# A context lag of two, and outputs finished in the expert blocks, in a two-layer mixture-of-experts transformer

### Which function is being tuned?

```python
# layer 0: one head of 1024
q, k, v = split(x @ W_qkv.T)                       # no causal mask
x = layernorm(x + softmax(q @ k.T / 32) @ v @ W_out.T)
# 8 experts, top 2 of softmax(router logits + 0.1 * language weights)
x = layernorm(x + sum_k top_p[k] * (gelu(x @ w1[e_k] + b1[e_k]) @ w2[e_k] + b2[e_k]))
# layer 1: 16 heads of 64, causal
q, k, v = split(x @ W_attn + b_attn)
x = layernorm(x + causal_softmax(q @ k.T / 8) @ v @ W_proj + b_proj)
# 8 experts, top 1: w = the largest softmax probability
x = layernorm(x + w * (gelu(x @ W1[e] + b1[e]) @ W2[e] + b2[e]))
```

### What does the change do?

1. Attention 1: `pe_av` runs two steps behind `pe_p2` and no longer one; ScalarE's and VectorE's normalisation of a group moves with it.
2. Attention 0: the fourth 512-column slice of tile i's scores is computed after the transposes of tile i-1.
3. Output projection: the residual is added on TensorE, as a matmul of the identity with the residual rows into the same bank; VectorE takes statistics from PSUM, and ScalarE normalises from PSUM. A bank is free again when ScalarE has normalised it.
4. Experts 1: each scattered row now carries four more bf16 columns, which hold the token's number and its softmax sum. Each block scales, adds the residual, normalises, and scatters its rows straight to the output (`pool_out`, one after the other). The `yg` table, the gathers behind it and the closing combination are gone from layer 1. Rows are gathered into four buffers, one block earlier.
5. Both gates: the row tables raise their semaphore before the weight tables are computed.

```diff
+def pe_scores0(m, E, i, ns):
+    if i > 0 and ns % 2 == 0:
+        E.wait_ge(s["a0_e"], 2 * (i - 1) + ns // 2 + 1)
+    for dc in range(DC):
+        t = E.matmul(m.bank(ns), m.yT(dc, i * 128, 128), m.xT(dc, ns * 512, 512), ...)
+    t.then_inc(s["a0_s"], 1)
 def pe_attn0(m, E):
         if i < NT:
-            for ns in range(4):
...
+            for ns in range(3):
+                pe_scores0(m, E, i, ns)
...
                 t.then_inc(s["a0_t"], 1)
+        if i < NT:
+            pe_scores0(m, E, i, 3)
+        if 0 <= j < NT:
 def pe_attn1(m, E):
-    for sx in range(len(STEPS) + 1):
+    for sx in range(len(STEPS) + 2):
...
-        if sx > 0:
-            pe_av(m, E, sx - 1)
+        if sx >= 2:
+            pe_av(m, E, sx - 2)
 def pe_proj1(m, E):
                 if i >= 2:
-                    E.wait_ge(s["pj_ev"], 2 * (i - 2) + hf + 1)
+                    E.wait_ge(s["g1_lnx"], i - 1)
...
+                E.matmul(bk, m.idb[:, :], m.Xp(i)[:, hf * 512: hf * 512 + 512], start=False, stop=False)
 def dve_meta(m, E, own, f):
-    own.inc(E.tensor_copy(m.B2I[:, 0:NB], eb))
+    E.tensor_copy(m.B2I[:, 0:NB], eb).then_inc(s[gk + "meta"], 1)
...
+    if f == "f1":
+        return
 def dve_attn1(m, E, own):
-        if sx - 2 in LASTSTEP:
-            dve_norm1(m, E, LASTSTEP.index(sx - 2))
+        if sx - 3 in LASTSTEP:
+            dve_norm1(m, E, LASTSTEP.index(sx - 3))
 def dve_proj1(m, E, own):
-            for h in range(2):
-                E.wait_ge(s["pj_mm"], 2 * i + h + 1)
-                E.tensor_tensor(r[:, h * 512:(h + 1) * 512], m.bank(2 * (i % 2) + h),
-                                m.Xp(i)[:, h * 512:(h + 1) * 512], ALU.add).then_inc(s["pj_ev"], 1)
-            dve_ln(m, E, own, "g1_lnx", i, r).then_inc(s["g1_lns"], 1)
+            E.wait_ge(s["pj_mm"], 2 * i + 2)
+            dve_ln(m, E, own, "g1_lnx", i, m.pj(i)).then_inc(s["g1_lns"], 1)
-def dve_comb1(m, E, own):
...
+def dve_ffn1(m, E, own):
+    dve_b1(m, E, own, f, 0)
+    dve_xgT(m, E, f, 0)
+    for b in range(NB):
+        E.wait_ge(s["f1_b2"], 16 * (b + 1))
+        for st in range(2):
+            x = m.xn(b, st)
+            own.inc(E.tensor_copy(m.CI[:, 2 * b + st: 2 * b + st + 1], x[:, D:D + 2].bitcast(I32)))
+            own.step(E.reciprocal(m.rs[:, st:st + 1], x[:, D + 2:XC].bitcast(F32)))
+            E.scalar_tensor_tensor(m.xb(st), m.b2(), m.rs[:, st:st + 1], x[:, 0:D], ALU.mult,
+                                   ALU.add).then_inc(s["f1_xb"], 1)
+        if b + 1 < NB:
+            dve_b1(m, E, own, f, b + 1)
+            dve_xgT(m, E, f, b + 1)
...
+        for st in range(2):
+            for hf in range(2):
+                E.scalar_tensor_tensor(m.yo(b, st)[:, hf * 512:(hf + 1) * 512], m.acc2(st, hf), m.rs[:, st:st + 1],
+                                       m.xb(st)[:, hf * 512:(hf + 1) * 512], ALU.mult, ALU.add).then_inc(s["f1_yv"], 1)
+        for st in range(2):
+            dve_ln(m, E, own, "f1_cx", 2 * b + st, m.yo(b, st)).then_inc(s["f1_cs"], 1)
-def act_comb1(m, E, ao):
...
+def act_ffn1(m, E, ao):
+    for b in range(NB):
+        for hc in range(HC):
+            E.activation(m.hT(hc), m.acc1(n), AF.Gelu, bias=m.b1(b, hc), scale=1.0).then_inc(s["f1_ge"], 1)
+        if b >= 1:
+            act_out(m, E, ao, b - 1)          # act_ln of the two tiles, in place
+        if b + 1 < NB:
+            E.activation(m.ex[:, 0:1], m.cst[:, C_EPS:C_EPS + 1], AF.Gelu)
+    act_out(m, E, ao, NB - 1)
+def pool_out(m, E, d, b, st):
+    n = 2 * b + st
+    E.wait_ge(s["f1_cx"], n + 1)
+    if n >= 1:
+        E.wait_ge(s["f1_ys"], 16 * n)
+    E.indirect_dma_start(d["x_out"], bass.IndirectOffsetOnAxis(ap=m.CI[:, n:n + 1], axis=0), m.yo(b, st),
+                         None).then_inc(s["f1_ys"], 16)
 def pool_ffn1(m, E, d):
     for b in range(1, NB):
         for k in range(2):
             E.wait_ge(s["f1_h"], (b - 1) * HC + 4 * (k + 1))
             pool_w(m, E, f, "w1", k, d["w1c"], m.WI[:, 2 * b + k: 2 * b + k + 1], bound)
+        E.wait_ge(s["f1_xb"], 2 * b)
+        pool_b2(m, E, d, f, b)
+        if b + 1 < NB:
+            pool_rows(m, E, d, b + 1)
         E.wait_ge(s["f1_y"], (b - 1) * HC + 4)
         pool_w(m, E, f, "w2", 0, d["w2c"], m.WI[:, 2 * b: 2 * b + 1], bound)
-        if b + 1 < NB:
-            E.wait_ge(s["f1_tr"], 2 * b + 2)
-            pool_xg(m, E, d, f, b + 1)
+        if b >= 2:
+            pool_out(m, E, d, b - 2, 0)
         E.wait_ge(s["f1_y"], b * HC)
         pool_w(m, E, f, "w2", 1, d["w2c"], m.WI[:, 2 * b + 1: 2 * b + 2], bound)
-        E.wait_ge(s["f1_yv"], 4 * b)
-        pool_b2(m, E, d, f, b)
+        if b >= 2:
+            pool_out(m, E, d, b - 2, 1)
+    for b in range(NB - 2, NB):
+        for st in range(2):
+            pool_out(m, E, d, b, st)
```

More of the change, by code:

```diff
@@ L33 @@
 UCOLS = 18432
+XC = D + 4
 C_IOTA = 0
@@ L56 @@
     + [f + n for f in ("f0_", "f1_")
-       for n in ("xg", "tr", "xc", "h", "ge", "y", "yv", "ys0", "ys1", "bs", "b2", "cs", "cx")]
-    + ["f0_ct", "f0_ctc", "yg0", "yg1", "yg2", "yg3"]
+       for n in ("tr", "xc", "h", "ge", "y", "yv", "bs", "b2", "cs", "cx")]
+    + ["f0_xg", "f1_xg0", "f1_xg1", "f1_xb", "f0_ys0", "f0_ys1", "f1_ys"] + ["f0_ct", "f0_ctc", "yg0", "yg1", "yg2", "yg3"]
     + ["f0_w1_%d" % i for i in range(8)] + ["f0_w2_%d" % i for i in range(8)]
@@ L260, in Xp, with pj, xrow, rowsum @@
                 else self.W[:, 32768 + (tt - 8) * D: 32768 + (tt - 7) * D])
-    def rp(self, i):
-        return self.Uf(9216 + (i % 2) * 2048, D)
+    def pj(self, i):
+        return self.PS_A[:, (i % 2) * 1024:(i % 2 + 1) * 1024]
     def xpT(self, i):
         return self.U[:, 13312 + (i % 2) * 1024: 14336 + (i % 2) * 1024]
+    def xrow(self, tt):
+        return self.X[:, tt * XC:(tt + 1) * XC]
+    def rowsum(self, tt):
+        return self.X[:, tt * XC + D + 2:(tt + 1) * XC].bitcast(F32)
+    def xn(self, b, st):
+        o = (2 * (b % 2) + st) * XC
+        return self.W[:, o:o + XC]
+    def xb(self, st):
+        return self.W[:, 4608 + st * 2048: 6656 + st * 2048].bitcast(F32)
+    def yo(self, b, st):
+        o = 8704 + (2 * (b % 4) + st) * 2048
+        return self.W[:, o:o + 2048].bitcast(F32)
     def wk1(self, dc, c0, w):
@@ L489, in pe_xtr @@
     s = m.s
-    E.wait_ge(s[f + "_xg"], 32 * (b + 1))
+    if f == "f0":
+        E.wait_ge(s["f0_xg"], 32 * (b + 1))
+    else:
+        E.wait_ge(s["f1_xg%d" % (b % 2)], 32 * (b // 2 + 1))
     if b > 0:
@@ L680, in pe_proj1 @@
                 if i >= 2:
-                    E.wait_ge(s["pj_ev"], 2 * (i - 2) + hf + 1)
+                    E.wait_ge(s["g1_lnx"], i - 1)
+                if i == 0 and hf == 0:
+                    E.wait_ge(s["x2"], 16 * (NT + 2))
                 bk = m.bank(2 * (i % 2) + hf)
@@ L1035, in dve_attn1 @@
     n = P1_V
-    for sx in range(len(STEPS) + 2):
+    for sx in range(len(STEPS) + 3):
         if sx < len(STEPS):
@@ L1071, in dve_proj1 @@
             dve_rank(m, E, own, "g1_", i - 4, 1)
-def dve_comb1(m, E, own):
+def dve_ffn1(m, E, own):
     s = m.s
[L1076 to L1084, removed]
+    f = "f1"
+    HC, NB = FF[f]["HC"], FF[f]["NB"]
+    dve_b1(m, E, own, f, 0)
[11 more added lines that the diff above has]
+            dve_xgT(m, E, f, b + 1)
+        E.wait_ge(s["f1_xb"], 2 * (b + 1))
+        E.wait_ge(s["f1_y"], (b + 1) * HC)
+        if b >= 4:
+            E.wait_ge(s["f1_ys"], 32 * (b - 3))
+        for st in range(2):
+            for hf in range(2):
+                E.scalar_tensor_tensor(m.yo(b, st)[:, hf * 512:(hf + 1) * 512], m.acc2(st, hf), m.rs[:, st:st + 1],
+                                       m.xb(st)[:, hf * 512:(hf + 1) * 512], ALU.mult,
+                                       ALU.add).then_inc(s["f1_yv"], 1)
+        for st in range(2):
+            E.wait_ge(s["f1_yv"], 4 * b + 2 * st + 2)
+            dve_ln(m, E, own, "f1_cx", 2 * b + st, m.yo(b, st)).then_inc(s["f1_cs"], 1)
+            E.wait_ge(s["f1_cs"], 2 * b + st + 1)
 def dve_program(m, E):
@@ L1241, in act_attn1 @@
             t.then_inc(s["p2_e"], 1)
-        if sx > 0 and sx - 1 in LASTSTEP:
-            u = LASTSTEP.index(sx - 1)
-            E.wait_ge(s["av_s"], sx)
+        if sx - 2 in LASTSTEP:
+            u = LASTSTEP.index(sx - 2)
+            E.wait_ge(s["av_s"], sx - 1)
             if u >= 2:
@@ L1268, in act_proj1, with act_out @@
             E.activation(m.ex[:, :], m.z[:, :], AF.Exp, bias=m.nm4[:, 0:1], scale=1.0,
-                         accum_out=m.dd[:, t:t + 1]).then_inc(s["g1_gxd"], 1)
-def act_comb1(m, E, ao):
-    s = m.s
[L1274 to L1277, removed]
+                         accum_out=m.rowsum(t)).then_inc(s["g1_gxd"], 1)
+def act_out(m, E, ao, b):
+    for st in range(2):
+        t = 2 * b + st
+        E.wait_ge(m.s["f1_cs"], t + 1)
+        act_ln(m, E, ao, t, m.yo(b, st), m.yo(b, st)).then_inc(m.s["f1_cx"], 1)
+def act_ffn1(m, E, ao):
+    s = m.s
+    f = "f1"
+    HC, NB = FF[f]["HC"], FF[f]["NB"]
+    for b in range(NB):
```

(44 more changed lines are left out.)

38 lines of the change are left out of this document (20 added, 18 removed).

### What does the profiler show before the change?

One profiled execution on the slowest core, in us unless ns is written; L12 is line 12 of the kernel. 1 busy time (PEld: TensorE's weight loads), 2 busy tenths in 40 slices (PEclk: granted clock), 3 DMA queues, 4 the chain that ended last, 5 costly groups with the idle time before them and its releaser, 6 DMA issues.

```text
span 3103.4 us, 49655 instructions; the slowest of 8 cores (3050.3 to 3103.4 us)
## 1 busy us (share of the span) xinstructions
PE 2691.9 (87%) x17328; PEld 1531.8 (49%) x17328; DVE 987.2 (32%) x2236; ACT 1111.6 (36%) x2038; POOL 710.1 (23%) x751
## 2 busy tenths in 40 slices
PE   6999993999999999999999994988888887758880
PEld 2444442665665666656656652433343333345550
DVE  1225563000001001001001005336888882742226
ACT  1113441221322322322313214624777776522114
POOL 4000113333333333333333313300000000133331
PEclk9999996999999999999999996999999999979995
DMA  9974997799659938667481118415656552139756
GB/s 149 331 191 75 137 142 153 143 178 212 137 95 187 219 72 153 147 117 183 78 201 49 28 36 235 121 28 86 110 96 116 98 82 69 38 111 288 246 168 217
DMA packets 126092, 428.39 MB, mean 138 GB/s; under 512 B 52232, under 2 KB 52248, under 8 KB 101792
## 3 DMA queue, kind: packets, MB, share of 16 engines
q0 software_dynamic: 102288, 351.57, 55.9%
q1 hardware_dynamic: 23568, 73.64, 7.0%
HBM read 1029.46 MB, written 148.90 MB: 380 GB/s over the span
## 4 chain that ended last, share of the span: by engine, by line
PE 77%; DMA 6%; issue 5%; DVE 5%; ACT 5%; POOL 1%; another core or an unknown queue 1%; DVEq 0%; ACTq 0%; POOLq 0%; SPq 0%
PE PS_A L516 23%; PE PS_T L531 12%; PE PS_V L531 12%; PE PS_A L443 4%; PE PS_V L648 3%; PE PS_A L610 3%; DMA W<-w2c_d,WI 3%; ACT W L1236 2%; PE PS_V L467 2%; PE PS_A L383 2%; PE PS_T L573 2%; PE PS_A L403 2%; PE PS_V L573 2%; PE PS_V L479 2%; PE PS_A L630 1%
## 5 line engine op out<-in xcount | busy, mean ns | idle before, releaser
L1177 ACT ACTIVATE U<-PS_A,b1s 128x256 bf16<-128x256 f32 x856 | 404.9, 473 | 1146.2 <-PE PS_A L516 1101.5
L516 PE MATMUL PS_A<-U,W 128*128 128x256 bf16 x6848 | 771.1, 274 | 26.3 <-ACT U L1177 13.8
L516 PEld LDWEIGHTS PS_A<-U,W 128*128 128x128 bf16 x6848 | 621.2, 98 | 178.4 <-issue 37.2
L531 PE MATMUL PS_T<-W,U 128*128 128x512 bf16 x1712 | 512.6, 381 | 18.4 <-DMA W<-w2c_d,WI 12.0
L531 PE MATMUL PS_V<-W,U 128*128 128x512 bf16 x1712 | 512.4, 381 | 0.0
L1327 POOL DMA_INDIRECT W<-l_w,WI x316 | 312.9, 990 | 696.3 <-PE PS_A L516 390.4
L1010 DVE TENSOR_REDUCE OH<-PS_A 128x1 f32<-128x512 f32 (+3 forms) x640 | 368.5, 608 | 136.1 <-PE PS_A L613 82.6
L947 DVE COPY U<-PS_A 128x1024 bf16<-128x1024 bf16 x76 | 49.2, 687 | 1028.1 <-PE PS_A L495 1027.9
L531 PEld LDWEIGHTS PS_V<-W,U 128*128 128x128 bf16 x1712 | 168.2, 98 | 204.4 <-issue 4.2
L531 PEld LDWEIGHTS PS_T<-W,U 128*128 128x128 bf16 x1712 | 166.3, 98 | 207.9 <-issue 24.8
L610 PE MATMUL PS_A<-W,X 128*128 128x512 bf16 (+3 forms) x640 | 217.9, 347 | 42.3 <-DVE OH L1010 37.5
(11 more groups left out here) (258 smaller groups left out, 2694.2 us busy)
## 6 DMA issues: line engine op xcount, KB each, us to landing
yg_d<-U SPq DMA_DIRECT2D x76, 512.0 KB
xs_d<-W POOLq DMA_DIRECT2D x16, 2048.0 KB, 79.2
w2t_d<-l_w POOLq DMA_DIRECT2D x8, 2048.0 KB, 56.4
w1c_d<-l_w POOLq DMA_DIRECT2D x8, 2048.0 KB, 18.2
w2c_d<-l_w POOLq DMA_DIRECT2D x8, 2048.0 KB, 18.4
W<-l_w POOLq DMA_DIRECT2D x8, 1024.0 KB
U<-x_in SPq DMA_DIRECT2D x16, 512.0 KB, 22.8
X<-W SPq DMA_DIRECT2D x32, 256.0 KB, 5.2
```

The lines of the kernel that those rows point to most:

```text
L516: t = E.matmul(m.acc1(n), m.w1(f, k)[:, w0:w0 + 128], m.xgT()[:, dc, :], start=(dc == 0), stop=(dc == DC - 1))
L531: t = E.matmul(m.acc2(st, hf), m.hT(hc)[:, st * 128:(st + 1) * 128], m.w2(f, k)[:, w0:w0 + 512], start=(hc == 0), stop=(hc == HC - 1))
L1177: E.activation(m.hT(hc), m.acc1(n), AF.Gelu, bias=m.b1(b, hc), scale=1.0).then_inc(s[f + "_ge"], 1)
```

### What were the times without the change?

| | us |
|---|---|
| median of 3 runs | 3129.64 (3114.63, 3129.64, 3288.3) |
| the profiled execution, its time | 3104.93 |
| the profiled execution, its span on the slowest core | 3103.4 |
| spans of the 8 cores | 3050.3 to 3103.4 |
| TensorE busy | 2691.9 (87%) |
| ScalarE busy | 1111.6 (36%) |
| VectorE busy | 987.2 (32%) |
| GpSimd busy | 710.1 (23%) |

### What did the forecast say?

Four stretches were taken as bound differently, by TensorE's waits, VectorE's maxima and chain, and the closing tail: minus 12, 27, 11, 4 and 65 us, plus 10, is minus 109; from 3105 to 3115 this gave 3005 us, range 2975 to 3045.

### What happened to the run time?

Run time went down by 1.4%.

The changed kernel takes 3078.81 us (median of 4 runs, 3067.87 to 3265.61), the kernel before 3122.47 us on the same footing. The ratio of the two is 0.9859, with a 95% interval of 0.9809 to 0.9908: 1.4% faster, some 44 us, where 110 us were forecast. 3078.8 us lies above the range of 2975 to 3045 us.

A forecast was written before the change was run, and what follows sets the result against it.

The forecast's parts named there:

- the charge for the expert blocks of layer 1: Experts 1: two normalisations with table switches per block, a third transfer kind and a scatter wait on GpSimd, plus 10 us.
- attention 1: Second attention: a lag of two covers TensorE's 40.1 us wait for the exponential, not all regained, minus 27 us.
- attention 0: First attention: the last score slice covers TensorE's 14.0 us of waits for VectorE's copy, minus 12 us; with its gate minus 14.
- VectorE's maxima become the limit: Second attention: VectorE, already busy 67.0 of 78 us, limits the gain from the lag of two to 27 us.
- The tail behind the last expert product: End of kernel: only the last block's two tiles remain after the last expert product, some 20 us, minus 65 us.
- The output projection: Projection after attention 1: two VectorE additions of 0.69 us per tile go, TensorE is bound near 5.6 us, minus 11 us.
- The second gate: Gate before experts 1: early row tables are worth some 2 us at each gate, minus 4 us for both.
- The strongest counter-case: Normalisations and serial scatters lengthen each of 15 expert blocks by 6 us, the lag brings nothing: about 3085 us.

### Why was the prediction wrong?

The forecast was 3005 us against 3105 to 3115 us, a gain of about 109 us. The gain is 44 us (ratio 0.9859, interval 0.9809 to 0.9908). The direction was right. Three terms of the sum held, and three failed: the charge for the expert blocks of layer 1, attention 1 and attention 0.

The main cause, on the core that sets the time, is in the expert blocks of layer 1. The output now leaves them as scatters that GpSimd issues between the weight loads, which cost on the second die, and on the first die TensorE waits longer for weights. The sum charged 10 us; the stage grew by 22 us in the median core (257.9 to 280.3), and by 44 us (260.9 to 305.2) on the core that came last. The step that failed is "a third kind of transfer on the weights' queue, and a scatter wait on GpSimd: plus 10 us", a cost of the right kind with a half to a quarter of its size. On that last core this is 34 us over the charge, where attention 1 lacks 22 us and attention 0 lacks 24; in the median core it is 12, and attention 1, with 22 us, is the largest miss. The growth has two parts.

The first part is the scatters. With the output rows written by plain stores from SyncE, as the kernel before wrote its blocks, the second die's stage took 273 and not 290 us, the slowest core's 283 and not 305, and the tail 13 and not 18; the first die's stage didn't move (272 and 273 us). The ratio went from 0.9859 to 0.9713 (0.9619 to 0.9808), but only 22 to 27 of those 45 us stand in the stage and the tail. On one chip, the kernel with plain stores took 3019 us, and the changed kernel is estimated at 3043 (3024.7 measured with a shorter attention 1, plus the 18 us of that): 24 us. On another, plain stores took 17 us off the kernel with the row gathers moved. Against the kernel that scatters without waiting, plain stores are 32 us quicker, by widely spread runs. Three other kernels with plain stores have ratios of 0.9793, 0.9740 and 0.9716. With only the wait of one scatter for the next taken away, and the scatters kept, the second die's stage was 284 us and the ratio 0.9837 (0.9691 to 0.9983), not distinguishable from the changed kernel's. So what is shown to cost is the scatters in GpSimd's program and queue, and not the wait alone. The prediction read the cost off one core's busy times and waits, and the program's time is that of the slowest of eight cores. The clock adds to it: on core 7 TensorE was busy 250.1 us and no longer 235.8 for the same matmuls, at a mean granted clock of 0.89 (0.95 before), and it idled 57 us of the stage and no longer 25.

The second part, 10 to 18 us of the stage on both dies, is there without scatters too, and its cause stays open. On the first die it is about what TensorE waits longer for weights (15 us before on core 0, 35 after, 34.5 with plain stores). The first die's stage took 256 us before the change. It stayed at 267 to 283 us without the scatters, with the row gathers moved behind the first half of the second weight matrix (w2), without GpSimd's wait for VectorE, and with the 8 extra bytes of each row left out; without ScalarE's normalisation it was 281. What these kernels share is VectorE's larger load (153 us of busy time in the stage, 59 before) and rows fetched one block earlier. Neither was tried alone, and ScalarE's work wasn't taken away together with the scatters.

The second term that failed is attention 1, forecast at minus 27 us, measured at minus 5 (495.0 to 490.2 us). "VectorE's maxima become the limit" was right. The sum then took their busy share (67 of 78 us) as the limit, and the limit was the order of VectorE's work. It stopped for ScalarE's reciprocal at the end of most groups (45 of 64 on core 7), with the next maxima behind that stop, and the lag of two had moved this stop along with the context product. With the finishing multiplication one step later in VectorE's order, and nothing else, attention 1 took 471.9 us on all cores. That is 23 us less than before the change, near the 27 of the forecast. So the mechanism of the lag holds: TensorE's wait for the exponential (40.1 us) was there and could be removed, and in the changed kernel the wait for the maxima grew in its place (from 20.3 to 50.3 us in one window on core 7).

The third is attention 0 with its gate, forecast at minus 14 us, measured at plus 4 (307.8 to 311.9), and at 297.8 to 313.3 in the eight other kernels that share this stage with the changed one; only the lowest of these comes near the forecast gain, and the plus 4 is no more than they differ by. The step that failed was to take the wait of one engine for the path of the stage. The 15 or 16 small waits per core for VectorE's copy became 4 or 5 longer ones, 14.5 us on core 7 before and 13.0 after, behind VectorE's waits for input rows. The products from first score to last context took 2 us less (271.3 to 268.9 us), and the stretch behind them, which ends with a wait for gathered rows, took 6 more (36.5 to 43.0). The DMA share in the second half of the stage was 0.98 to 1.01 before and after, and the profile of the kernel before showed it at nine tenths or more in two of the stage's slices. That the full queues set the pace is read from these numbers; no run took load off them.

The other terms held. The tail behind the last expert product was forecast to shrink by 65 us and shrank by 67 (84.6 to 17.6 us). The output projection was forecast at minus 11 and gave minus 10 (93.8 to 83.9). The second gate gave 3 us (33.8 to 30.8), for 2 forecast from the early row tables.

Two sums of the prediction were loose. 3105 to 3115 less 109 is 2996 to 3006 us, so that 3005 stands at the upper end. The strongest counter-case, in which normalisations on ScalarE and serial scatters make each of 15 blocks 6 us longer and the lag brings nothing, was put at 3085 us, near the measured 3079; but its own terms (minus 92 for the gains that are left, plus 90) add up to 3103 to 3113. The blocks grew by 1.5 us in the median core and 3 on the slowest, and not by 6. That it came so near was luck. Of its mechanism the scatters and the lag are right. ScalarE's part isn't: without its normalisations and table loads the stage was no shorter (281 and 292 us on the two dies, 273 and 290 with them).

### What carries over to other kernels?

A wait that is removed can come back at the next thing in order: look, before counting it as a gain, at what that engine or queue would wait for instead, and take a DMA share near 1.0 as a sign that the transfers may set the pace of the stage. In an engine's own program a short wait in front of frequent small work can cost more than its length; moving it one step later gave 18 us here, for 11 us of waits. Work that is moved from a tail into a busy stage has to be priced on the slowest core, queue by queue. Output transfers in the program that also feeds the weights cost some 20 us on one die here. Handing them to another engine gave that back; taking away only the wait between them didn't.

### What did the runs show of the hardware?

On the slower die, TensorE's signals (semaphore increments) are recorded in bunches. Its products of 0.9 us each signal one by one; in experts 1 of the changed kernel cores 4 to 7 show 23 to 33 pairs of signals less than 0.3 us apart, most sets after a pause of over 1 us, and cores 0 to 3 show none. ScalarE, VectorE and GpSimd then resume together (core 7; start, duration, engine, line, idle before):

```profile
2897.88 1.91 PE L552 MATMUL PS_A<-U,W 128*128 128x256 bf16 x16
2897.95 0.20 ACT L1349 ACTIVATE ex<-cst_sb 128x1 f32<-128x1 f32 x1
...
2900.56 0.99 POOL L1490 DMA_INDIRECT x_out<-W,CI  x1 [0.27 <-issue]
2904.20 1.41 DVE L1134 SCALAR_TENSOR_TENSOR W<-PS_T,rs,W 128x512 f32<-128x512 f32 x2 [8.14 <-DMA x_out<-W,CI]
2904.21 0.84 ACT L1344 ACTIVATE U<-PS_A,b1s 128x256 bf16<-128x256 f32 x2 [6.06 <-remote]
2904.83 2.50 PE L552 MATMUL PS_A<-U,W 128*128 128x256 bf16 x11 [5.04 <-ACT U L1344]
2904.98 1.01 POOL L1399 DMA_INDIRECT W<-w2c_d,WI  x1 [3.43 <-remote]
```

ScalarE's GELU needs TensorE's first product, started at 2897.88, and begins at 2904.21 within 0.01 us of VectorE. Before the change the same count was 0 to 7, with plain stores 10 to 16, with plain stores, gathers behind w2 and more buffers 7 to 9. On another chip (plain stores and 2048-byte rows) the bunches were on cores 0 to 3, 9 to 19 of them. They don't go in step with the stage: the kernel with only the gathers moved had 8 to 18 and the longest stage (309 us). The traces of the same cores also lack records, of 120 signals of a kind up to 21, and lack next to none on the other die; this is the likely reason why waits there are "remote", and their split by releaser is uncertain. The trace doesn't say what holds the signals, and that the profiling itself has a part in it isn't excluded.

Gathered rows of 2056 bytes travelled as 4112-byte packets that averaged 226 to 410 ns in the stage, by core and kernel, with medians of 160 to 214 ns. The 4096-byte packets had medians of 159 to 160 ns in all kernels, and averaged 201 to 231 ns while the rows were 2048 bytes. All packets of both sizes together averaged 202 to 239 ns in the changed kernel and 201 to 231 before it. So the 8 extra bytes aren't shown to cost packet time, and leaving them out didn't shorten the stage.
